# The second query block's products beside the first's during the norm, and the first key evacuations one slot up

### Which function is being tuned?

```python
def _layernorm(x, axis=-1, eps=1e-05):
    m = jnp.mean(x, axis=axis, keepdims=True)
    v = jnp.var(x, axis=axis, keepdims=True)
    return (x - m) / jnp.sqrt(v + eps)
...
latents = _layernorm(x)
hidden = jnp.concatenate([context, latents], axis=1)
q = (latents @ Wq.T).reshape(b, q_len, H, HD)      # Wq: 1536 x 2048
k = (hidden @ Wk.T).reshape(b, s_len, KV, HD)      # Wk: 384 x 2048
v = (hidden @ Wv.T).reshape(b, s_len, KV, HD)
...
x = x + _L1_xattn_ref(_layernorm(x), ctx_4096, ...)  # third sublayer: top_k over ctx, the search below
```

### What does the change do?

The second query block is computed during the norm beside the first, four feature blocks behind it, into `stp` and `pvo`, two PSUM banks that stand free until attention starts; its weights are split before the norm. The high and low parts of the third block's weights come before the evacuations of the first two blocks, and both evacuations come before VectorE's first search. The later blocks use the pairs of `acc` in the other order. The first key evacuations move from slot 11 to slot 10, and key block 0 goes ahead of key block 1; the number of search levels per slot is worked out from those slots.

```diff
@@ -270,8 +270,9 @@
         K_UNITS, V_UNITS = KB * J, SC * J // 2
         LAST = SLOTS + 9
         K_SLOT = (6, 11, 16)
-        K_FIRST = (11, 11, 16)
-        FIRST_KEYS = [(1, 0)] + [(m, j + m) for j in range(J - 1) for m in range(2)][:-1] + [(0, J - 1), (1, J - 1)]
+        K_FIRST = (10, 10, 16)
+        FIRST_KEYS = [(0, 0)] + [(m, j + 1 - m) for j in range(J - 1) for m in range(2)] + [(1, J - 1)]
+        BEHIND = 4
         V_SLOT = (24, 25, 29, 30, 30)
         EARLY_C = {33: (0, 1), 34: (2, 3), 35: (4, 5), 36: (6, 7)}
         LATE_C = {0: (8, 9, 10), 1: (11, 12, 13), 2: (14, 15)}
@@ -831,16 +832,22 @@
             mean_square(0, acc_s)
             split_w(0, 0, 1, 0)
             std(0)
+            split_w(1, 1, 1, 0)
             split_y(0, 0, yt)
 
             def query_hi(m, par):
                 act.wait_ge(acc_done, m + 1)
-                nc.scalar.activation(two(q_stage[:, par, 0, :]), acc[:, 2 * par:2 * par + 2, 0:NH_TOK], ACT.Copy,
-                                     scale=1.0 / WS).then_inc(acc_hi, 1)
-
-            split_w(1, 1, 1, 0)
+                if m == 1:
+                    for h, place in enumerate((stp, pvo)):
+                        ins = nc.scalar.activation(q_stage[:, par, 0, half(h)], place[:, 0:NH_TOK], ACT.Copy, scale=1.0 / WS)
+                else:
+                    bank = 2 - 2 * par if m else 0
+                    ins = nc.scalar.activation(two(q_stage[:, par, 0, :]), acc[:, bank:bank + 2, 0:NH_TOK], ACT.Copy,
+                                               scale=1.0 / WS)
+                ins.then_inc(acc_hi, 1)
+
+            split_w(2, 0, 1, 1)
             query_hi(0, 0)
-            split_w(2, 0, 1, 1)
             query_hi(1, 1)
             def kv_part_hi(c):
                 if c == 0:
@@ -1139,12 +1146,30 @@
             def y_ready(u):
                 return lambda j: pe.wait_ge(ylo_ready, u * J + j + 1)
 
-            def query_block(m, par, wait=None):
+            def query_block(m, par):
                 pe.wait_ge(w_lo, m + 1)
-                product(2 * par, w16[1][:, par], y, J, wait).then_inc(acc_done, 1)
-
-            query_block(0, 0, y_ready(0))
-            query_block(1, 1)
+                product(2 - 2 * par, w16[1][:, par], y, J).then_inc(acc_done, 1)
+
+            def first_queries(m, j):
+
+                for l in range(2):
+                    for r in range(2 - l):
+                        for h in range(2):
+                            place = (acc[:, h, 0:NH_TOK], (stp, pvo)[h][:, 0:NH_TOK])[m]
+                            mm = nc.tensor.matmul(place, w16[1][:, m, l, j, :], y[:, j, r, half(h)],
+                                                  start=(j == 0 and l == 0 and r == 0), stop=(j == J - 1 and l == 1))
+                if j == J - 1:
+                    mm.then_inc(acc_done, 1)
+
+            pe.wait_ge(w_lo, 2)
+            pe.wait_ge(std_ready, 1)
+            for j in range(J):
+                pe.wait_ge(ylo_ready, j + 1)
+                first_queries(0, j)
+                if j >= BEHIND:
+                    first_queries(1, j - BEHIND)
+            for j in range(J - BEHIND, J):
+                first_queries(1, j)
             with pe.Fori(1, QB // 2) as i:
                 for par in range(2):
                     pe.wait_ge(acc_evac, 2 * i + par - 1)
@@ -1166,7 +1191,7 @@
                     elif not isinstance(b, int) or b > 0:
                         pe.wait_ge(acc_evac, ACC2 + b * PER_B - (3, 0)[m])
                     else:
-                        pe.wait_ge(acc_evac, ACC2 - m)
+                        pe.wait_ge(acc_evac, ACC2 - 1 + m)
                 for l in range(2):
                     for r in range(2 - l):
                         for h in range(2):
@@ -1583,6 +1608,7 @@
             for j in range(J):
                 add_squares(0, j, j % 2, acc_q, (sq, yt)[j // 2 % 2])
             moments(0, acc_s, acc_q, xc, lambda: weight_lo(0, 0, 1))
+            weight_lo(1, 1, 1)
             normalise(0, 0, xc, yt)
 
             for t, value in ((limit[:, :], float(TOPK - 1)), (best[:, :, :, SORTED:32], GONE), (bad[:, :], 0.0)):
@@ -1680,15 +1706,20 @@
 
             def query_lo(m, par):
                 dve.wait_ge(acc_hi, m + 1)
-                split_lo(two(q_stage[:, par, 1, :]), acc[:, 2 * par:2 * par + 2, 0:NH_TOK],
-                         two(q_stage[:, par, 0, :]), 1.0 / WS).then_inc(acc_evac, 1)
-
-            weight_lo(1, 1, 1)
+                if m == 1:
+                    for h, place in enumerate((stp, pvo)):
+                        ins = split_lo(q_stage[:, par, 1, half(h)], place[:, 0:NH_TOK], q_stage[:, par, 0, half(h)], 1.0 / WS)
+                else:
+                    bank = 2 - 2 * par if m else 0
+                    ins = split_lo(two(q_stage[:, par, 1, :]), acc[:, bank:bank + 2, 0:NH_TOK],
+                                   two(q_stage[:, par, 0, :]), 1.0 / WS)
+                ins.then_inc(acc_evac, 1)
+
+            weight_lo(2, 0, 1)
             query_lo(0, 0)
+            query_lo(1, 1)
             sort_first()
             search(QUERY_LEVELS[0])
-            weight_lo(2, 0, 1)
-            query_lo(1, 1)
             search(QUERY_LEVELS[1])
             def kv_part_lo(c):
                 dve.wait_ge(kv_hi, c + 1)
```

### What did one profiled run look like?

How to read it: one execution, slowest core, us unless ns; L and a number is a source line. 1 busy time by engine, 2 the same in 40 slices (tenths; PEclk the granted TensorE clock), 3 DMA queues, 4 the chain that set the end, 5 groups by cost and what they waited for, 6 DMA issues and landing times.

```text
span 2272.4 us, 33345 instructions
## 1 busy us (share of the span) xinstructions
PE 2041.2 (90%) x11696; PEld 1163.9 (51%) x11696; DVE 1627.3 (72%) x4310; ACT 690.0 (30%) x1402; POOL 673.4 (30%) x554
## 2 busy tenths in 40 slices
PE   6999989999999999999999999899796899992187
PEld 3455555555555555555555555455453455551023
DVE  7887787888978878878788788587357432227774
ACT  4222203224223232242242322233233211115670
POOL 4200203224233342242243332122225100115590
PEclk8999999999999999999999999999898999995588
DMA  6464524324233342252243323553332221110002
GB/s 245 167 228 154 161 75 148 79 62 141 60 91 119 69 135 65 65 160 70 50 142 75 102 75 67 172 176 115 121 128 77 95 75 55 58 53 0 0 0 117
DMA packets 141233, 229.85 MB, mean 101 GB/s; under 512 B 69362, under 2 KB 94194, under 8 KB 136690
## 3 DMA queue, kind: packets, MB, share of 16 engines
q1 hardware_dynamic: 136500, 220.04, 31.1%
q0 software_dynamic: 4608, 8.20, 1.4%
HBM read 191.89 MB, written 26.21 MB: 96 GB/s over the span
## 4 chain that ended last, share of the span: by engine, by line
PE 73%; DVE 16%; issue 4%; POOL 2%; ACT 2%; DMA 1%; DVEq 0%; SPq 0%; POOLq 0%; ACTq 0%
PE acc L1130 17%; PE acc L1173 15%; PE acc L1186 11%; PE acc L1289 8%; PE acc L1198 6%; DVE over L1633 5%; PE stp L1247 4%; PE pvo L1262 4%; PE sco L1227 2%; POOL y L647 1%; PE sco L1091 1%; PE sco L1273 1%; DVE maps L2009 1%; PE acc L1379 1%; DVE passed L1637 1%
## 5 line engine op out<-in xcount | busy, mean ns | idle before, releaser
L1633 DVE TENSOR_SCALAR_CACHE_REDUCE over<-t,best 128x622 f16<-128x622 f32 x640 | 521.6, 852 | 0.9
L1130 PE MATMUL acc<-y,w 128*128 128x400 f16 x2688 | 465.3, 335 | 15.1 <-POOL y L647 13.2
L1173 PE MATMUL acc<-c,wkv 128*128 128x411 f16 x2304 | 428.2, 339 | 9.1 <-DVE k_stage L1571 5.8
L671 POOL TENSOR_TENSOR p<-p,p 128x400 f16<-128x400 f32 (+1 forms) x224 | 219.0, 978 | 668.8 <-ACT p L901 668.4
L1130 PEld LDWEIGHTS acc<-y,w 128*128 128x128 f16 x2688 | 262.2, 98 | 216.4 <-POOL y L647 15.4
L1186 PE MATMUL acc<-wkv,c 128*128 128x384 f16 (+1 forms) x1920 | 342.4, 331 | 0.0
L1173 PEld LDWEIGHTS acc<-c,wkv 128*128 128x128 f16 x2304 | 222.7, 98 | 187.3 <-issue 15.9
L899 ACT ACTIVATE p<-stp 128x400 f32<-128x400 f32 (+1 forms) x224 | 112.5, 502 | 645.7 <-PE stp L1247 642.8
L1186 PEld LDWEIGHTS acc<-wkv,c 128*128 128x128 f16 (+1 forms) x1920 | 187.8, 101 | 128.8 <-issue 13.3
L1721 DVE TENSOR_REDUCE head_max<-sco 100x1 f32<-100x822 f32 x128 | 129.2, 1009 | 70.3 <-PE sco L1227 69.8
L1571 DVE SCALAR_TENSOR_TENSOR w<-w,w 128x2048 f16<-128x2048 f32 x30 | 68.7, 2290 | 145.2 <-ACT w L820 145.2
(11 more groups left out here) (238 smaller groups left out, 2600.2 us busy)
## 6 DMA issues: line engine op xcount, KB each, us to landing
t<-ctx SPq DMA_DIRECT2D x64, 722.0 KB, 4.4
c<-ctx SPq DMA_DIRECT2D x128, 361.0 KB, 3.8
w_a<-wo SPq DMA_DIRECT2D x32, 768.0 KB, 4.3
w<-w SPq DMA_DIRECT2D x16, 1024.0 KB, 4.8
w<-wq SPq DMA_DIRECT2D x12, 1024.0 KB, 7.9
x<-x SPq DMA_DIRECT2D x4, 1600.0 KB, 11.9
latent_split<-y SPq DMA_DIRECT2D x2, 3200.0 KB, 16.0
out<-x SPq DMA_DIRECT2D x16, 400.0 KB, 2.4
```

The lines of the kernel that those rows point to most:

```text
L671: nc.gpsimd.tensor_tensor(p16[0:w, k % 4, 1, :], p32[0:w, k % 2, :], p16[0:w, k % 4, 0, :], ALU.subtract).then_inc(plo_done, 1)
L1130: mm = nc.tensor.matmul(acc[0:rows, bank + h, 0:NH_TOK], wb[:, l, j, :], rhs[:, j, r, half(h)], start=(j == 0 and l == 0 and r == 0), stop ...
L1173: mm = nc.tensor.matmul(acc[:, K_BANK[m] + h, 0:SH], wkv[:, l, j, m * P:(m + 1) * P], c16[:, r, j, half(h, SH)], start=(j == 0 and l == 0 ...
L1633: nc.vector.tensor_scalar(over[:, side, :], t32[:, 2 * (q % TR) + side, NQ:NC], lst[:, side, probe:probe + 1], None, ALU.is_gt, ALU.add, a ...
```

### How long did it take before?

| what | us |
|---|---|
| median of 3 runs | 2277.74 |
| profiled execution | 2274.49 |
| span of its trace | 2272.4 |
| TensorE matmul busy | 2041.2 (90%) |
| VectorE busy | 1627.3 (72%) |
| ScalarE busy | 690.0 (30%) |
| GpSimd busy | 673.4 (30%) |

### What was expected?

TensorE was taken to set the pace, its query blocks waiting for VectorE's low weights. Query stage 0 plus keys (2.5 us of wait, some 1.5 of slow clock) were summed to about 3.5 us: 2274.2 us, range 2269.8 to 2278.2.

### Faster or slower?

New time over old: 0.9978, so close to no change.

The changed kernel takes 2273.15 us (median of 20 runs, 2266.65 to 2276.59), the kernel before beside it 2276.82 us (20 runs, 2271.77 to 2282.76). The ratio is 0.9978 with a 95% interval of 0.9969 to 0.9987: faster by 0.13 to 0.31%, or 3 to 7 us. The profiled execution of the changed kernel has a span of 2269.4 us. The changed kernel's runs fall into two groups by the granted TensorE clock over the whole run, which is why medians of the same program differ by some us: nine runs with 0.949 of full speed took 2266.65 to 2271.49 us, eleven with 0.944 to 0.948 took 2272.99 to 2276.59 us.

The account below looks back on a forecast made before the run.

Parts of the forecast that it names:

- The likeliest of the three cases: Whole kernel's time within 0.2% of the kernel before: chance 0.59, against 0.34 for faster and 0.07 for slower.
- the query block brings 0: Query stage: moving block 1's 16.4 us of matmuls beside the norm gains 0, within 2 us, as VectorE's work remains.
- The lower clock behind it: After TensorE's some 10 us idle ahead of block 3: a lower granted clock probably loses about the 1.9 us gained.
- the strongest way to be slower: Doubled matmuls fall behind the norm at the lower clock, search chain 6 us late, time 2281 us; slower had chance 0.07.
- the keys: Key block 2: six search levels instead of seven ahead of the evacuation; wait and slow clock shrink, about 3.5 us in sum.
- 2.5 us off the wait: Ahead of key block 2: one search level less on VectorE shortens TensorE's 5.83 us wait by 2.5 us.
- The clock term: Key block 2's matmuls: some 1.5 us of slow clock saved if the shorter wait keeps the clock up.
- TensorE is full afterwards, so this stays: Behind the key stage: TensorE has no idle room, so the keys' gain, about 3.5 us in sum, lasts to the end.

### Why was the prediction right, and where it was off?

The main cause of the measured gain is that VectorE does one level less of its background search ahead of the first key evacuation, six instead of seven, so that TensorE's third key block (key block 2) waits 3.71 us for it instead of 5.83. With that evacuation's slot alone moved in the kernel before, the ratio is 0.9980 (0.9968 to 0.9992), as with the whole change (0.9978, 0.9969 to 0.9987); with the second query block beside the norm alone it is 1.0006 (0.9993 to 1.0020).

**The forecast was 2274.2 us, 3.5 us under the kernel before; measured were 2273.15 and a gain of 3 to 7 us.** The sign and the time are right. That 3.5 and the 3.7 us between the medians come so close is in part luck: in the first trace of each kernel only 0.8 us had been won at the first attention scores, and on the mean of all traces the stage of the keys, from the first keys to the first scores, gained 2.9 us. The likeliest of the three cases, within 0.2%, is not borne out so clearly: the ratio is 0.22% faster, and its interval, 0.13 to 0.31%, lies on both sides of that line.

**That the query block brings 0, because VectorE's work is moved and not removed: right, in cause and size.** The low weights of block 3 were forecast for 103.4 us, and block 3 starts at 103.29; sort and eight levels were forecast at 22.3 us and took 22.37; the idle time was forecast at some 10 us and is 9.46. The lower clock behind it was forecast to cost about the 1.9 us gained, and costs 2.2: block 3 takes 18.64 us, block 1 took 16.43 in the kernel before, both as the chain of work that ended last has them. The first keys start at 256.22 us, before at 256.02. That it was the order of VectorE's work is shown by the kernel in which four of the eight levels stand behind these weights: no wait ahead of block 3, the first keys at 244.89 us, 2262.25 us in all, ratio 0.9942 (0.9927 to 0.9957). Over the whole span of the kernel before, TensorE's matmuls are busy for 90% and VectorE for 72%, but in the stretch from 90 to 106 us of the changed kernel VectorE has 15.58 of 16 us and TensorE 6.54, and there taking work off TensorE brought nothing. The Trainium skill, in "Perfetto Trace Analysis", Identifying the Most-Contended Engine, says to optimise first the engine with the highest occupancy. This stretch agrees, with VectorE as that engine. The Trainium skill, in "Perfetto Trace Analysis", Optimization Strategy, has one look at the gaps of an engine within a regime and at what it is waiting for. The trace agrees: TensorE's gap of 9.46 us ahead of block 3 ends with VectorE's low weights.

**That the strongest way to be slower is TensorE falling behind the norm: it did not happen.** The doubled matmuls of blocks 0 and 1 end near 76.6 us (forecast 76.5), and the granted clock is 1.00 in each stretch from 50 to 77 us.

**The step that was mis-sized is the keys: 2.5 us off the wait and "some 1.5 us of slow clock if the shorter wait keeps the clock up".** The sum was that key block 2 would start one level, 2.5 us, earlier and then perhaps run at full clock. The wait itself went from 5.83 to 3.71 us, 2.1 instead of 2.5, since VectorE began this search 21.49 us behind the first keys and not 21.14. One level less (2.4 us) could not end a wait of more than two levels. The clock term is no fixed sum. In the kernel before it was 1.3 us, 18.38 us for the 96 matmuls of key block 2 against 17.05 at full clock. In the first trace of the changed kernel the shorter wait did not keep the clock up, and the 96 matmuls took 19.55 us, 1.2 more than before. In the second trace of the same program, and in those of the kernels with the slot alone moved and with four search levels moved behind the low weights of block 3, the clock fell earlier, behind the 3.4 to 3.6 us wait for the latents; the first keys then took 35.38 to 36.74 us instead of 33.87, key block 2 had 0.51 to 2.12 us to wait, and it ran at full clock in 17.04 or 17.05 us. With seven levels ahead a slow start gained little, as VectorE was later in any case: 114.05 us from the first keys to the first scores in the one trace with it, 114.49 and 114.72 without. With six it is 110.63 to 111.06 us three times and 113.52 once. On the mean of these traces (111.5 against 114.4) the slot is worth 2.9 us, and between 0.5 and 4.1 in a single pair.

**"TensorE is full afterwards, so this stays": only in the mean, and not shown in single traces.** The attention batches behind it are the same instructions in all eight traces and took 1088.93 to 1095.39 us, 6.5 us apart, more than the 3.7 us between the medians. In the first trace of each kernel 0.8 us of the 3.0 us difference in span had been won by 370 us, and 2.2 us came in these batches. Two traces of the kernel before differ there by 2.4 us. Whether the stage's 2.9 us is the whole of the measured 3 to 7, or the earlier start also changes on average how often the clock falls later, stays open: the interval allows both. With the evacuation one slot further up, five levels behind the start of the search, the wait was gone and the stage shorter still (110.13 us), yet the ratio was 0.9989 (0.9979 to 0.9999), and this trace has the long attention batches (1095.31 us). It was no single execution: all ten runs of this kernel had a granted clock of 0.944 to 0.947 over the whole run and took 2273.12 to 2278.30 us, while nine of 20 runs of the changed kernel had 0.949 and at most 2271.49 us. Against the two traces of the changed kernel, both of runs with 0.949, its attention batches took 6.2 and 6.4 us more and its keys 0.5 and 3.4 us less. Why the clock falls more there is not shown, and these ten runs were made on another chip.

### What carries over to other kernels?

Before matmuls are moved into idle time of TensorE, look at what the next matmuls behind them wait for. Here it was another engine's queue: of the 16.4 us of moved matmuls the next block started 11.6 us earlier, and these were lost again to 9.46 us of waiting and 2.2 us of slow clock. With that queue reordered, four search levels behind the low weights instead of ahead of them, the first keys came 11.1 us earlier than in the kernel before, and the time was 14.9 us shorter, the key slot's share included. A fixed order of foreground and background work on one engine has to be dealt out anew when the consumer gets faster. Where a gain of a few microseconds is read from one pair of traces, compare it first with what unchanged instructions differ by between traces, here up to 6.5 us.

### What did the runs show of the hardware?

A wait of TensorE of nearly the same length was followed by a fall of the granted clock in some executions and not in others. Behind TensorE's wait for the latents, ahead of the first keys, the clock stayed up after 3.23, 3.56 and 3.57 us (33.87 to 33.90 us for the first keys) and fell after 3.37, 3.41, 3.44 and 3.64 us (35.38 to 36.74 us) and after 3.60 us (granted clock 0.83 from 256 to 275 us). The rows by stretch of the second trace of the changed kernel show it (busy time of TensorE, its weight loads, VectorE, ScalarE and GpSimd, then the granted clock).

```profile
256.00:275.00 19.00, 19.00 (x93) 9.81 (x92) 12.77 (x12) 9.01 (x13) 10.40 (x7) 0.85 0.88 269
290.00:300.00 10.00, 9.49 (x55) 5.12 (x54) 9.23 (x32) 1.71 (x2) 0.00 (x0) 1.00 0.55 158
```

The first trace has 1.00 and 0.66 in these two stretches: the fall moved from the second wait to the first. The Trainium skill, "TensorE: Matmul & The Clock Gate", What's actually happening, says of the start of a kernel that the number of matmuls that run at the lower clock varies from run to run with the same kernel. These two traces show such a difference in the middle of one program: the first keys take 33.87 us in one and 36.69 in the other.
